# First gather stage of a two-layer graph network: four quarters of 32 partitions, with 32x32 transposes on VectorE

## The edit

The edge list is cut into quarters, and a step takes one block of 512 edges from each, 104 steps of 16 gathers. Each quarter has 32 partitions; the 64 channels lie in two bands of 32 along the free dimension. VectorE's 32x32 transposes take the place of TensorE's, the mask comes by DMA with a broadcast to the 32 partitions of its quarter, and TensorE only forms the message, with four products a step. The order of the edge rows within a block is changed, and the indices with it; the first stage makes both index tables by VectorE transposes ahead of the scatter indices. The node stage joins three spanning nodes instead of one.

```diff
-    HB = NBLK // 2
-    MID = HB * BLK
+    EQ = EP // 4
+    QB = EQ // BLK
+    W = 32
+    JQ = BLK // W
+    BANDS = C // W
+    SRC_BITS = 5
+    assert QB * BLK * 4 == EP and W == 1 << SRC_BITS and JQ == 16 and BANDS == 2
+    IPP = EP // P
+    IDX_A = IPP // W
...
-                    for i in (h, h + NI // 2):
+                    for i in (2 * h, 2 * h + 1):
...
+                dve.wait_ge(src_in, 16 * 11)
+                nc.vector.transpose(src_quarters.rearrange("p b a -> p (b a)").bitcast(F32), quarter_rows[:, :].bitcast(F32)).then_inc(src_made, 1)
+                for k in range(KH):
+                    nc.vector.transpose(src_cols[:, k, :, :].bitcast(F32),
+                                        src_rows[:, k, :].bitcast(F32).rearrange("p (w j) -> p j w", j=J)).then_inc(src_made, 1)
+
                 def to_row(result, edges, add):
 
-                    once.link(nc.vector.tensor_scalar(second[:, :], edges, MID - 0.5, float(1 - 2 * MID), ALU.is_gt, ALU.mult))
-                    if add is not None:
-                        once.link(nc.vector.tensor_tensor(second[:, :], second[:, :], add[:, :], ALU.add))
-                    once.link(nc.vector.scalar_tensor_tensor(out=result[:, :], in0=edges, scalar=2.0, in1=second[:, :],
-                                                             op0=ALU.mult, op1=ALU.add))
-
-
+                    once.link(nc.vector.tensor_copy(edge_i[:, :], edges))
+                    once.inc(nc.vector.tensor_scalar(in_band[:, :], edge_i[:, :], W - 1, 4, ALU.bitwise_and, ALU.logical_shift_left))
+                    once.link(nc.vector.tensor_scalar(in_row[:, :], edge_i[:, :], SRC_BITS, JQ - 1, ALU.logical_shift_right, ALU.bitwise_and))
+                    once.link(nc.vector.tensor_tensor(in_band[:, :], in_band[:, :], in_row[:, :], ALU.add))
+                    once.link(nc.vector.tensor_scalar(edge_i[:, :], edge_i[:, :], 9, 9, ALU.logical_shift_right, ALU.logical_shift_left))
+                    if add is None:
+                        once.link(nc.vector.tensor_tensor(result, edge_i[:, :], in_band[:, :], ALU.add))
+                    else:
+                        once.link(nc.vector.tensor_tensor(in_row[:, :], edge_i[:, :], in_band[:, :], ALU.add))
+                        nc.vector.tensor_tensor(result, in_row[:, :], add[:, :], ALU.add).then_inc(idx_made, 1)
...
             U = 4
-            recv_in = tensor(s2, "recv_in", [P, U, J, 2 * C])
-            mask_in = tensor(s2, "mask_in", [2, U, BLK], BF16)
-            send_in = tensor(s2, "send_in", [P, U, J, 2, C])
-            mask = tensor(s2, "mask", [P, 2, BLK])
-            filled = tensor(s2, "filled", [P, 2, BLK])
-            joined = tensor(s2, "joined", [P, 2, BLK])
-            hidden = tensor(s2, "hidden", [P, 2, BLK])
-            maxima = tensor(s2, "maxima", [P, 2, BLK])
-            max_rows = tensor(s2, "max_rows", [P, U, J * 2 * C])
-            w2_twice = tensor(s2, "w2_twice", [P, P])
-            ps_recv = [banks(s2, f"ps_recv{b}", [P, BLK]) for b in range(2)]
-            ps_send = [banks(s2, f"ps_send{b}", [P, BLK]) for b in range(2)]
-            ps_mask = banks(s2, "ps_mask", [P, BLK])
-            ps_msg = banks(s2, "ps_msg", [P, BLK])
-            ps_back = [banks(s2, f"ps_back{b}", [P, J, P]) for b in range(2)]
...
+            M = 3
+            TILE = JQ * C
+            def parts(at, n):
+                return hid2[:, at * TILE:(at + n) * TILE].rearrange("p (u f) -> p u f", u=n)
+            recv_in, send_in, max_rows = parts(0, U), parts(U, U), parts(2 * U, U)
+            assert NI * P >= 3 * U * TILE
+            mask = tensor(s2, "mask", [P, U, BLK], BF16)
+            recv_t = tensor(s2, "recv_t", [P, BANDS, BLK])
+            send_t = tensor(s2, "send_t", [P, BANDS, BLK])
+            filled = tensor(s2, "filled", [P, 2, BANDS, BLK])
+            joined = tensor(s2, "joined", [P, 2, BANDS, BLK])
+            hidden = tensor(s2, "hidden", [P, 2, BANDS, BLK])
+            maxima = tensor(s2, "maxima", [P, 2, BANDS, BLK])
+            w2_quarters = tensor(s2, "w2_quarters", [P, BANDS, BANDS, P])
+            ps_msg = [banks(s2, f"ps_msg{b}", [P, BANDS, BLK]) for b in range(M)]
...
+            def by_row(tile):
+                return tile.rearrange("p (j b w) -> p b j w", b=BANDS, w=W)
+            def by_band(tile):
+                return tile.rearrange("p b (j w) -> p b j w", w=W)
             @block.sync
             def _(sp):
-                recv_v = recv_edges.rearrange("(k p j t) c -> p k (j t c)", p=P, j=J, t=2)
-                max_v = max_edges.rearrange("(k p j t) c -> p k (j t c)", p=P, j=J, t=2)
-                mask_v = same_max.rearrange("(t k c) -> t k c", t=2, k=HB)
+                recv_v = recv_edges.rearrange("(q k p j) c -> q k p (j c)", q=4, p=W, j=JQ)
+                max_v = max_edges.rearrange("(q k p j) c -> q k p (j c)", q=4, p=W, j=JQ)
+                mask_v = same_max.rearrange("(q k c) -> q k c", q=4, c=BLK)
                 sp.wait_ge(w2_clear, 1)
-                for h in range(2):
-                    sp.dma_start(w2_twice[h * C:(h + 1) * C, h * C:(h + 1) * C], W2).then_inc(w2_in, 16)
+                for q in range(4):
+                    for b in range(BANDS):
+                        sp.dma_start(w2_quarters[q * W:(q + 1) * W, b, :, q * W:(q + 1) * W],
+                                     W2[b * W:(b + 1) * W, :].rearrange("c (d e) -> c d e", e=W)).then_inc(w2_in, 16)
                 def load(r, s):
                     k = r * U + s
                     at_least(sp, recv_turned, k - U + 1)
-                    sp.dma_start(recv_in[:, s, :, :].rearrange("p j c -> p (j c)"), recv_v[:, bass.ds(k, 1), :].rearrange("p a f -> p (a f)")).then_inc(loaded[s], 16)
-                    at_least(sp, mask_spread, k - U + 1)
-                    sp.dma_start(mask_in[:, s, :], mask_v[:, bass.ds(k, 1), :].rearrange("t a c -> t (a c)")).then_inc(loaded[s], 16)
+                    for q in range(4):
+                        sp.dma_start(recv_in[q * W:(q + 1) * W, s, :], recv_v[q, k]).then_inc(recv_got[s], 16)
+                    at_least(sp, max_done, 2 * (k - U + 1))
+                    for q in range(4):
+                        sp.dma_start(mask[q * W:(q + 1) * W, s, :], mask_v[q, k].partition_broadcast(W)).then_inc(mask_got[s], 16)
                 def store(r, s):
                     k = r * U + s
                     at_least(sp, rows_made, k + 1)
-                    sp.dma_start(max_v[:, bass.ds(k, 1), :].rearrange("p a f -> p (a f)"), max_rows[:, s, :]).then_inc(stored[s], 16)
-                pipeline(sp, HB, U, [(0, load), (3, store)])
+                    for q in range(4):
+                        sp.dma_start(max_v[q, k], max_rows[q * W:(q + 1) * W, s, :]).then_inc(stored[s], 16)
+                pipeline(sp, QB, U, [(3, store), (0, load)])
                 for s in range(U):
-                    sp.wait_ge(stored[s], 16 * (HB // U))
+                    sp.wait_ge(stored[s], 64 * (QB // U))
             @block.gpsimd
             def _(pool):
-                nc.gpsimd.memset(w2_twice[:, :], 0.0).then_inc(w2_clear, 1)
+                nc.gpsimd.memset(w2_quarters[:, :, :, :], 0.0).then_inc(w2_clear, 1)
                 def gather(r, s):
                     k = r * U + s
-                    at_least_apart(pool, send_turned, k - U + 1, pool_passed)
-                    for t in range(2):
-                        for j in range(J):
-                            pool.indirect_dma_start(out=send_in[:, s, j, t, :], out_offset=None, in_=send_table,
-                                                    in_offset=bass.IndirectOffsetOnAxis(ap=src_cols[:, t * HB + k, j:j + 1], axis=0)
-                                                    ).then_inc(gathered[s], 16)
-                pipeline(pool, HB, U, [(0, gather)])
+                    at_least(pool, send_turned, k - U + 1)
+                    for j in range(JQ):
+                        m = k * JQ + j
+                        pool.indirect_dma_start(out=send_in[:, s, j * C:(j + 1) * C], out_offset=None, in_=send_table,
+                                                in_offset=bass.IndirectOffsetOnAxis(ap=src_quarters[:, m % IDX_A, m // IDX_A:m // IDX_A + 1], axis=0)
+                                                ).then_inc(gathered[s], 16)
+                pipeline(pool, QB, U, [(0, gather)])
             @block.tensor
             def _(pe):
                 def message(r, s):
                     k = r * U + s
                     at_least(pe, hidden_done, k + 1)
-                    at_least(pe, max_done, k)
-                    nc.tensor.matmul(ps_msg[:, :], w2_twice[:, :], hidden[:, s % 2, :], start=True, stop=True).then_inc(msg_done, 1)
-                def turn_back(r, s):
-                    k = r * U + s
-                    if k == HB - 1:
-                        at_least(pe, max_done, k + 1)
-                    at_least(pe, rows_made, k - 1)
-                    for j in range(J):
```

(142 more changed lines are left out.)

103 lines of the change are left out of this document (39 added, 64 removed).

## What the kernel has to compute

```python
def layer0(h, src, dst, W1, b1, W2, b2):              # h: normalised nodes, 12500 x 64
    x_i, x_j = h[dst], h[src]
    e = jnp.concatenate([x_i, x_j - x_i], axis=-1)
    m = jax.nn.relu(e @ W1 + b1) @ W2 + b2            # one message per edge
    out = jax.ops.segment_max(m, dst, num_segments=12500)
    return jnp.where(jnp.isfinite(out), out, 0.0)

def reference(x, src, dst, edge_attr, ...):
    h = relu(layernorm(x)); x = x + layer0(h, src, dst, ...)
    h = relu(layernorm(x)); x = x + layer1(h, src, dst, edge_attr, ...)
    return x
```

## The kernel as it stood

| | |
|---|---|
| time, median of 3 runs | 5312.05 us (5311.81 to 5312.66) |
| the profiled execution: time, span | 5318.25 us, 5316.5 us |
| busy: TensorE, VectorE, ScalarE, GpSimd | 2663.1, 2045.4, 1392.2, 3572.1 us |
| first gather stage, by its gathers | from 306 to 2386 us of the span |
| node stage, by its first and last work | from 2401 to 2555 us |

### Profiler output for the unedited kernel

The page is one execution under the profiler, slowest core; times in us unless marked ns, Lnnn a source line. Parts: engine busy times, 40 slices in busy tenths (PEclk is TensorE's granted clock), DMA queues, the critical chain, the costliest instruction groups (busy, mean ns, idle before and its releaser), DMA issues. The chain is left out here.

```text
span 5316.5 us, 31647 instructions
## 1 busy us (share of the span) xinstructions
PE 2663.1 (50%) x8675; PEld 1535.7 (29%) x8675; DVE 2045.4 (38%) x2739; ACT 1392.2 (26%) x2486; POOL 3572.1 (67%) x3776
## 2 busy tenths in 40 slices
PE   2035555555555555550355544455555554467766
PEld 2012323222232232220122222222222222245545
DVE  7123333333333333335322222222222222389995
ACT  8011111111111111111122222222222222178883
POOL 6667777777777777777677777777777777611112
PEclk9995555555555555555666666666666666678897
DMA  9722232333322222331333333333333333399992
GB/s 353 224 60 78 78 80 80 78 79 80 79 78 80 80 78 78 82 73 44 87 103 104 109 99 108 109 98 109 109 98 109 109 98 109 97 369 424 416 420 93
DMA packets 351116, 696.71 MB, mean 131 GB/s; under 512 B 133445, under 2 KB 190543, under 8 KB 304247
## 3 DMA queue, kind: packets, MB, share of 16 engines
q1 hardware_dynamic: 204908, 558.27, 28.4%
q0 software_dynamic: 119328, 128.91, 12.2%
q10 hardware_dynamic: 26706, 7.50, 0.7%
HBM read 349.70 MB, written 344.74 MB: 131 GB/s over the span
## 5 line engine op out<-in xcount | busy, mean ns | idle before, releaser
L978 POOL DMA_INDIRECT pairs<-norm_table,node_sums x1664 | 1572.9, 945 | 525.3 <-issue 501.1
L711 POOL DMA_INDIRECT send_in<-send_table,node_sums x1664 | 1573.0, 945 | 507.4 <-issue 507.4
L991 PE MATMUL ps_pairs<-ident,pairs 128*128 128x128 f32 x1664 | 393.9, 382 | 1020.3 <-DMA pairs<-norm_table,node_sums 1019.9
L1082 DVE TENSOR_SCALAR hid<-ps_hid,vec 128x512 f32<-128x512 f32 x416 | 312.2, 751 | 1465.2 <-PE ps_hid L998 1464.8
L998 PE MATMUL ps_hid<-pairs_t,w1a 128*128 128x512 f32 x832 | 694.2, 932 | 0.0
L991 PEld LDWEIGHTS ps_pairs<-ident,pairs 128*128 128x128 f32 x1664 | 261.7, 193 | 1459.7 <-issue 1308.6
L1030 ACT COPY pairs_t<-ps_pairs 128x512 f32<-128x512 f32 x416 | 243.8, 586 | 1488.9 <-PE ps_pairs L991 1488.9
L723 PE MATMUL ps_msg<-hidden,w_twice 128*128 128x512 f32 x416 | 431.5, 1141 | 299.7 <-ACT hidden L765 299.7
L743 PE MATMUL ps_send<-ident,send_in 128*128 128x128 f32 x832 | 217.1, 411 | 696.4 <-DMA send_in<-send_table,node_sums 696.4
L1215 DVE TENSOR_TENSOR_SCAN total<-ps_mask,total,hid 128x1024 f32<-128x1024 f32 x208 | 488.7, 2350 | 50.3 <-PE ps_mask L1165 27.3
L780 DVE TENSOR_TENSOR_SCAN maxima<-mask,maxima,ps_msg 128x512 f32<-128x512 f32 x208 | 266.2, 1280 | 588.2 <-PE ps_msg L723 588.2
(11 more groups left out here) (174 smaller groups left out, 3045.9 us busy)
## 6 DMA issues: line engine op xcount, KB each, us to landing
hid_edges<-hid SPq DMA_DIRECT2D x104, 1024.0 KB, 4.5
hid<-hid_edges SPq DMA_DIRECT2D x104, 1024.0 KB
hid_edges<-rows SPq DMA_DIRECT2D x104, 1024.0 KB, 8.8
recv_edges<-node_sums SPq DMA_DIRECT2D x52, 1024.0 KB, 5.9
recv_in<-recv_edges SPq DMA_DIRECT2D x208, 256.0 KB
max_edges<-max_rows SPq DMA_DIRECT2D x208, 256.0 KB, 2.0
edge_in<-in_edge_attr_dram SPq DMA_DIRECT2D x415, 128.0 KB, 4.5
send_in<-send_table,node_sums POOLq DMA_INDIRECT x1664, 2.5
```

Of the source, the lines that this page charges most:

```text
L711: pool.indirect_dma_start(out=send_in[:, s, j, t, :], out_offset=None, in_=send_table, in_offset=bass.IndirectOffsetOnAxis(ap=src_cols[:, ...
L978: pool.indirect_dma_start(out=pairs[:, s, j, 0:C], out_offset=None, in_=norm_table, in_offset=bass.IndirectOffsetOnAxis(ap=src_cols[:, k, ...
L991: mm = nc.tensor.transpose(ps_pairs[s % 2][:, j::J], pairs[:, s, j, :], ident[:, :])
L1082: nc.vector.tensor_scalar(part, ps_hid[s % 2][:, :], vec[:, 0:1], None, ALU.add).then_inc(hid_made, 1)
```

## Timing with the edit

Slower: a run takes 2.9% more time than it did.

The kernel after the change takes 5467.87 us (median of 8 runs, 5466.48 to 5470.34) against 5312.04 us before, a ratio of 1.0294 with an interval of 1.0283 to 1.0305: slower by 155.8 us. The profiled execution of before was 6.2 us longer than the median, so the two spans differ by less, 5464.6 less 5316.5, 148.1 us.

What follows compares the result with a forecast made beforehand. The prediction took GpSimd's indirect gathers to bound the rebuilt stage. To 5312 us it added 184 us (160 for held gathers, 10 last step, 10 node stage, 4 index work), about 5496 us, range 5390 to 5610.

Steps and rivals of the forecast that it cites:

- removing TensorE's transposes and ScalarE's copies: In the rebuilt stage: the TensorE transposes, mask products and ScalarE copies that go were off the path.
- Its rival: In the rebuilt stage: if the transposes hold gathers off as well, the kernel passes 5600 us; no separate chance given.
- The floor of 20 us a step: In the rebuilt stage: the same 1664 gathers, as 104 steps of 16, keep a floor of 20.0 us a step.
- The hold: In the rebuilt stage: add and fill scans reading only SBUF, 3.9 us a step, delay gathers; 160 us taken.
- the upper case: In the rebuilt stage: if the wait grows with instruction length, gathers lose 1.9 us a step, 198 us.
- the add's share of the forecast: In the rebuilt stage: the add, estimated at 1.32 us, counted among 3.9 us a step, losing 0.31 us per us.
- The first stage: Ahead of the scatters: index work adds 4 us.
- The last step and the node stage: Last step: four message products of 2.1 us instead of one, +10 us; node stage: four more additions in ten steps, +10 us.

## Afterwards

### Why the prediction was right, and where its terms were wrong

**The main cause.** The kernel became slower because VectorE instructions that read both operands from SBUF hold off GpSimd's indirect gathers, and GpSimd bounds the stage. After the change the receiver rows are transposed by VectorE into SBUF instead of by TensorE into PSUM, so the masked scan that fills them forward (the fill scan) has its mask and its rows in SBUF. Of the 1664 gathers, 99 were held by it, for up to 1.0 us each, 94.7 us in all, and the stretch from first to last gather grew by 95.0 us of the 148.1 us by which the span grew. With the transposed receiver and sender rows written to PSUM and the rest of the change kept, the 1664 gathers took 944 ns in the mean (none over 0.98 us) and the kernel 5371.8 us instead of 5467.9. With only the fill scan moved to SBUF in the kernel before, it took 5391.6 us instead of 5311.7. The new layout, the transposes, the 104 steps of 16 gathers and the transfers in quarters were all present in the first of these runs and absent in the second, so they are not this cost. As the prediction said, removing TensorE's transposes and ScalarE's copies gained nothing: the gathers had never waited for them. Its rival, that the new transposes hold gathers as well, did not come about: none of the 307 gathers that started inside one took more than 0.98 us.

The Trainium skill, page "SBUF — State Buffer", section "SBUF: two separate sides", says that VectorE and GpSimd share one pair of ports, that a VectorE instruction with two SBUF inputs can claim it against a GpSimd instruction that reads SBUF, and that whichever starts first keeps the other out for its whole instruction. The traces agree with the hold (0.94 us against 1.91 us; the gathers' row indices lie in SBUF). They do not show GpSimd keeping the pair for its whole instruction: a gather of 0.94 us that gets in first lengthened the add by at most 0.08 us (1.301 us against a least of 1.224).

**The floor of 20 us a step, set by the gathers and their issue: right.** The 1664 gathers with 305 ns of issue each stayed, and without holds (both transposed inputs in PSUM) the stage takes 2076 us against 2079 before.

**The hold, forecast at 160 us, measured at 95: the step that was mis-sized.** The prediction took the loss per microsecond of two-operand VectorE work from the node stage (0.31 us) and multiplied it by 3.9 us a step, with a growing wait as the upper case. But in the traces a gather needs its access at one moment, some 0.05 to 0.1 us after its start, and a held one ends 0.75 us after the fill scan or 0.81 to 0.83 us after the add that held it, whenever it had started. So what counts is where each instruction starts against the gathers, 1.25 us apart. The two fill scans of a step run back to back for 2.46 us and mostly hold one gather for about 0.97 us, not two: 0.37 us per microsecond of their work, near the 0.31 assumed. The add of the sender rows, 1.23 us long, lost almost nothing, 0.02 us per microsecond. It starts one transpose after the last gather of its step has landed, at nearly the same place in the gathers' rhythm each time: in 101 of 104 steps a gather started before it or at most 0.04 us after it, got in first, and the next came when the add was about to end. With the scan's rows in PSUM the adds started some 0.07 us earlier against the gathers (in the median the nearest gather started 0.04 us after the add instead of 0.03 us before it), and the same add held 47 gathers for 1.0 us each. So it was luck of phase that the add's share of the forecast was nearly nothing here, and the 95 us themselves are set by phase: with the same operands the gathers were held for 111 us with the first stage's transfer cut, and for 73 us with 0.65 us of idle work ahead of the add, which made the kernel 25 us faster.

**The first stage, forecast at +4 us, measured at +35: the step that was missed.** The prediction counted only the index work ahead of the scatters. The index transposes among it took 5.6 us, near that. What was missed is the new transfer of sender indices, 127 rows of 6.6 KB: in the trace its 127 packets move almost always one at a time, from 25.3 to 69.5 us, most transfer engines stand idle (a share of 0.18 from 40 to 50 us, against 0.99 before), and the node rows wait: the first norm statistics start at 62.3 us instead of 31.0. Cut into 112 and 15 rows, the same bytes let them start at 39.3 us and the gather stage 20.7 us earlier. The other 14 us are about the remaining delay of the node rows (8 us) and the index transposes ahead of the scatters, from 189.3 to 194.9 us; no run takes these two apart. The Trainium skill, page "DMA: Bandwidth & Descriptors", section "Why a DMA increments its semaphore by 16 and not by 1", says that the number of engines is the largest up to 16 that divides the slowest dimension on both sides of the transfer, and that 127 partitions give 1. The traces agree: with 127 rows the share is 0.28 from 30 to 40 us and 0.18 in the ten after; with 112 and 15 up to 14 of the packets move at once, all are there by 29.1 us, and the share is 1.01 from 30 to 40 us.

**The last step and the node stage, forecast at +10 us each, measured at +5.4 and +17.6.** The four message products of the last step took 6.6 us where the single product of the kernel before took 2.1; the forecast had counted 8.4. The way from the last gather to the products became 1.3 us shorter, and what follows them 2.2 us longer. In the node stage a step has nine two-operand instructions of 0.82 us (five before), and the mean of its gathers rose from 1074 to 1267 ns, which is 19.3 us over 100 gathers. The forecast gave each new addition the 0.26 us that one had cost on average. But the three additions that open a step run without a gap, and in nine of the ten steps the gather that meets them is held over all three: these nine take 2.89 to 2.91 us and lose 17.6 us, the other thirty held gathers 14.4 us; before, 27 gathers were held for 12.6 us.

**The total.** The errors offset in part: 65 us too much for the hold, 31 too little for the first stage. With both inputs in PSUM and the transfer cut the kernel still took 5345.9 us, 34 us more than before: the change itself gains nothing. The direction rested on the right mechanism; that the time lay within 28 us of the forecast rested also on these two errors, which is luck.

### What to carry to other kernels

Where GpSimd's indirect transfers bound a stage, look at every VectorE instruction beside them and count its operands in SBUF: one operand left in PSUM (here by letting the 32x32 transpose write there) cost nothing that shows and kept the gathers at full rate. Such holds are set by phase and not by busy time, so a small edit elsewhere can move them by tens of microseconds; compare the mean of the gathers before crediting or blaming the edit. Two-operand instructions that do not wait for each other can run without a gap and hold a gather over the whole row of them; whether a gap between them helps was not tried. A transfer over 127 rows should be cut so that most of it spreads over the transfer engines, above all when other loads wait meanwhile.

### What the runs showed of the hardware that was not expected

- Whether an add holds a gather that starts with it turns on some 0.04 us: a gather that starts just before or up to 0.03 us after a two-operand add takes 0.95 us, one that starts 0.06 to 0.12 us after it takes 1.92 to 1.98 us, and at 0.04 to 0.05 us after it either occurs. For the fill scans the border is less sharp, between 0.05 and 0.10 us.
- Two fill scans let a held gather in between them, although the second starts some 0.08 us before the first has ended; three additions that overlap by the same 0.08 us do not, and the gather beside them takes 2.90 us. Why the two differ, no run shows.
- VectorE's 32x32 transposes, 1.2 us long and from SBUF to SBUF, do not hold gathers: those beside them took 0.94 us. Nor does a scan of 1.26 us with its mask in SBUF and its data in PSUM.
- A two-operand add of 1024 elements takes 1.22 us from SBUF and PSUM and, where no gather got in just ahead of it, 1.22 to 1.23 us from SBUF alone, and a scan of 512 elements with a float32 mask 1.28 us either way: the operand's place is seen in the gathers, not in the instruction itself.
